# A second scan stage of its own: the step-size chain in SBUF, the sums by pairs of states, the output projection later

### What does this kernel compute?

```python
def step(h, inp):                       # 16 states per channel
    u_t, dt_t, B_t, C_t = inp
    h = jnp.exp(dt_t[..., None] * A) * h + (dt_t * u_t)[..., None] * B_t[:, None, :]
    y_t = jnp.einsum('bds,bs->bd', h, C_t)
    return (h, y_t)
...
xz = x @ in_w;  u, z = jnp.split(xz, 2, axis=-1)
uc = jax.nn.silu(conv(u) + cb)
dt = jax.nn.softplus(dt_r @ dt_w + dt_b)
y = selective_scan(uc, dt, A, Bm, Cm, Dp)      # includes + u * Dp
y = y * jax.nn.silu(z)
return y @ out_w
```

### Which lines change?

The m1 stage gets its own functions; the m2 stage keeps the old ones. The two PSUM banks are used as one of 1024 columns (`pp`), so most pieces that were done in two halves are one instruction on VectorE and ScalarE. The step-size chain has a new SBUF tile `poly`, and its last product writes `dt` straight to SBUF, where ScalarE had copied it from PSUM. TensorE's order is now the same for each pair of states w: the spread of B for state 2w+2, the sums of pair w-2, and one group of the front or the tail. The z projection's halves use two different row halves of the array. The output projection of an item moves from slots 6 and 7 of the next item to its end, and the residual addition to the item after that. GpSimd's states are the odd ones from 3 to 15 where they were 1 to 13, its product stands ahead of the next input term, and the input of the item after next (`block_in`) stands behind pair 6. The core of the diff:

```diff
--- before.py
+++ after.py
+POOL_1 = (3, 5, 7, 9, 11, 13, 15)
+DVE_1 = tuple(s for s in range(NS) if s not in POOL_1)
...
+            poly = sb("poly", [P, L], to=st)
+            wout = [sb(f"wout{p}", [P, C], to=st) for p in range(2)]
...
+        pp = psum[:, 6:8, :]
+        pp_flat = pp.rearrange("p a b -> p (a b)")
...
+                def product(q, k):
+                    pool.wait_ge(ph.scan, NS * q.n + 2 * k + 2)
+                    pool.wait_ge(ph.c_in[k % 2], 16 * (4 * q.n + k // 2 + 1))
+                    item, before = last_user(RING_OF, q.par, k)
+                    wait(pool, ph.ysum, NS // 2 * (q.n + item) + before + 1)
+                    nc.gpsimd.tensor_tensor(prod[RING_OF[q.par][k]][:], hst[RING_OF[q.par][k]][:], c_sb[k % 2][:], ALU.mult).then_inc(ph.prod, 1)
...
+                def body(q, first, left):
+                    if first:
+                        block_in(q)
+                        block_in(q + 1)
+                        input_term(q, 0)
+                    for k in range(NS // 2):
+                        product(q, k)
+                        if k + 1 < NP:
+                            input_term(q, k + 1)
+                        if k == 6 and left > 1:
+                            block_in(q + 2)
+                        if k == 7 and left > 0:
+                            input_term(q + 1, 0)
...
+                def exp_part(m):
+                    act.wait_ge(ph.dt_ev, m.n + 1)
+                    nc.scalar.activation(expx, absx, ACT.Exp, scale=-1.0).then_inc(ph.ex, 1)
+                    act.wait_ge(ph.ex, m.n + 1)
+                    nc.scalar.activation(poly[:], expx, ACT.Square, bias=half_b).then_inc(ph.sqk, 1)
...
+                def front(m, w):
+                    if w == 1:
+                        z_out(m)
+                    if w == 2:
+                        x_out(m, 0)
+                    if w == 4:
+                        x_out(m, 1)
+                        silus(m)
+                    if w == 5:
+                        dt_out(m)
+                        exp_part(m)
+                    if w == 6:
+                        bc_out(m)
+                        log_part(m)
+                def body(q, first, left):
+                    if first:
+                        for m in (q, q + 1):
+                            square_in(m)
+                            scale_out(m)
+                        for w in range(NS // 2):
+                            front(q, w)
+                        decay_sb(q, 0)
+                        decay_sb(q, 1)
+                    for w in range(NS // 2):
+                        if w > 0:
+                            decay_ps(q, 2 * w + 1)
+                        if w < 7:
+                            decay_sb(q, 2 * w + 2)
+                        if left > 0:
+                            front(q + 1, w)
+                        if w == 3 and left > 1:
+                            square_in(q + 2)
+                        if w == 7 and left > 1:
+                            scale_out(q + 2)
+                    if left > 0:
+                        decay_sb(q + 1, 0)
+                        decay_sb(q + 1, 1)
...
+                def sum_pair(q, k):
+                    pe.wait_ge(ph.prod, NS // 2 * q.n + k + 1)
+                    for h in range(2):
+                        for j in range(2):
+                            i = nc.tensor.matmul(ypsum[:, h, :], ident[:], prod[RING_OF[q.par][k]][:, j, HALVES[h]],
+                                                 start=False, stop=(k == NS // 2 - 1 and j == 1))
+                    i.then_inc(ph.ysum, 1)
...
+                def project_z(m, scales, residuals):
+                    w, x = wpre[m.par], xp[m.par]
+                    pe.wait_ge(ph.xp, m.n + 1)
+                    pe.wait_ge((ph.wpre0, ph.wpre1)[m.par], 16 * (m.half + 1))
+                    pe.wait_ge((ph.shift0, ph.shift1)[m.par], 16 * (m.half + 1))
+                    pe.wait_ge(ph.sc_ev, scales)
+                    pe.wait_ge(ph.post_ev, up + residuals)
+                    for h in range(2):
+                        rows_h = HALF[h]
+                        i = nc.tensor.matmul(pp[:, h, :], w[rows_h, W_Z:W_Z + DI], x[rows_h, 4 + h + h * HL:4 + h + (h + 1) * HL],
+                                             start=True, stop=True)
+                    i.then_inc(ph.z_mm, 1)
...
+                def project_out(m, fronts, scales):
+                    pe.wait_ge(ph.yz, m.n + 1)
+                    pe.wait_ge((ph.wout0, ph.wout1)[m.par], 16 * (m.half + 1))
+                    pe.wait_ge(ph.bc_ev, fronts)
+                    pe.wait_ge(ph.sc_ev, scales)
+                    pe.wait_ge(ph.post_ev, up + m.n)
+                    for h in range(2):
+                        i = nc.tensor.matmul(pp[0:C, h, :], wout[m.par][:, :], y1[:, HALVES[h]], start=True, stop=True)
+                    i.then_inc(ph.post_mm, 1)
+                def body(q, first, left):
+                    second = q.k is None and q.c == 1
+                    if first:
+                        scale(q, 0)
+                        scale(q + 1, 0)
+                        project_z(q, 2, 0)
+                        for h in range(2):
+                            project_x(q, h)
+                        project_dt(q)
+                        project_bc(q)
+                        spread_b(q, 0)
+                        spread_b(q, 1)
+                    for w in range(NS // 2):
+                        if w < 7:
+                            spread_b(q, 2 * w + 2)
+                        elif left > 0:
+                            spread_b(q + 1, 0)
+                        if w == 2:
+                            skip_term(q)
+                        if w >= 2:
+                            sum_pair(q, w - 2)
+                        elif not first:
+                            sum_pair(q + -1, w + 6)
+                        if left > 0:
+                            if w == 0:
+                                project_z(q + 1, (q + 2).n, 0 if first or second else q.n - 1)
+                            if w == 1:
+                                project_x(q + 1, 0)
+                            if w == 3:
+                                project_x(q + 1, 1)
+                            if w == 4:
+                                project_dt(q + 1)
+                            if w == 5:
+                                project_bc(q + 1)
+                            if w == 7:
+                                spread_b(q + 1, 1)
+                        if w == 6 and left > 1:
+                            scale(q + 2, (q + 2).n)
+                        if w == 7 and not first:
+                            project_out(q + -1, (q + 2).n if left > 0 else ph.items, (q + 3).n if left > 1 else ph.items)
+                    if left == 0:
+                        for k in (6, 7):
+                            sum_pair(q, k)
+                        project_out(q, ph.items, ph.items)
...
+                def step_size(m, j):
+                    if j == 0:
+                        dve.wait_ge(ph.sqk, m.n + 1)
+                        nc.vector.scalar_tensor_tensor(out=poly[:], in0=poly[:], scalar=REST, in1=expx, op0=ALU.add,
+                                                       op1=ALU.mult).then_inc(ph.poly, 1)
+                    if j == 1:
+                        dve.wait_ge(ph.poly, 3 * m.n + 1)
+                        nc.vector.scalar_tensor_tensor(out=poly[:], in0=expx, scalar=-ROOT, in1=poly[:], op0=ALU.add,
+                                                       op1=ALU.mult).then_inc(ph.poly, 1)
+                    if j == 2:
+                        dve.wait_ge(ph.poly, 3 * m.n + 2)
+                        dve.wait_ge(ph.ln, m.n + 1)
+                        nc.vector.scalar_tensor_tensor(out=poly[:], in0=poly[:], scalar=-0.25, in1=logs, op0=ALU.mult,
+                                                       op1=ALU.max).then_inc(ph.poly, 1)
+                    if j == 3:
+                        dve.wait_ge(ph.poly, 3 * m.n + 3)
+                        nc.vector.tensor_tensor(dt[m.par][:], relu, poly[:], ALU.add).then_inc(ph.dt, 1)
+                    if j == 4:
+                        dve.wait_ge(ph.dt, m.n + 1)
+                        wait(dve, ph.pdbu, NP * (m.n - 1))
+                        nc.vector.tensor_tensor(dtu[m.par][:], us[m.par][:, 0, :], dt[m.par][:], ALU.mult).then_inc(ph.dtu, 1)
+                def residual(m):
+                    r = R[:, bass.ds(m.image * L, L)]
+                    dve.wait_ge(ph.post_mm, m.n + 1)
+                    nc.vector.tensor_tensor(r, r, pp_flat[0:C, :], ALU.add).then_inc(ph.post_ev, 1)
+                early = {12: 0, 14: 2}
+                late = {12: 1, 14: 3, 15: 4}
+                def body(q, first, left):
+                    second = q.k is None and q.c == 1
+                    if first:
+                        for j in range(5):
```

(234 more changed lines are left out.)

50 lines of the change are left out of this document (added).

### What does the profiler show before the change?

One profiled execution on the slowest core, in us unless ns is written; L12 is line 12 of the kernel. 1 busy time (PEld: TensorE's weight loads), 2 busy tenths in 40 slices (PEclk: granted clock), 3 DMA queues, 4 the chain that ended last, 5 costly groups with the idle time before them and its releaser, 6 DMA issues. The chain is left out here.

```text
span 4682.8 us, 40849 instructions
## 1 busy us (share of the span) xinstructions
PE 4121.8 (88%) x10016; PEld 1443.2 (31%) x10016; DVE 3772.8 (81%) x2998; ACT 2457.8 (52%) x2772; POOL 3502.6 (75%) x1079
## 2 busy tenths in 40 slices
PE   3899898998699999999999999999999999997888
PEld 1333333332233333333333333333333333332222
DVE  4888888886288888888888888888888888893555
ACT  2444444442455556555555555655555555544665
POOL 2888788885288888888988888888888888980000
PEclk8999999997599999999999999999999999997999
DMA  5555555554255655555555555555555555552222
GB/s 157 202 196 202 204 201 196 194 196 138 75 204 208 217 209 207 209 214 213 207 212 210 207 209 209 204 208 214 209 210 208 208 207 216 209 197 84 91 94 89
DMA packets 184767, 882.86 MB, mean 189 GB/s; under 512 B 24112, under 2 KB 32688, under 8 KB 118672
## 3 DMA queue, kind: packets, MB, share of 16 engines
q1 hardware_dynamic: 184720, 882.31, 52.4%
HBM read 845.87 MB, written 17.50 MB: 184 GB/s over the span
## 5 line engine op out<-in xcount | busy, mean ns | idle before, releaser
L595 POOL TENSOR_TENSOR prod<-hst,c_sb 128x2048 f32<-128x2048 f32 x512 | 2314.7, 4521 | 372.3 <-PE psum L987 238.0
L987 PE MATMUL psum<-prod,ident 128*128 128x512 f32 x4096 | 1985.0, 627 | 3.4 <-POOL prod L595 3.4
L1298 DVE TENSOR_TENSOR_SCAN hst<-dA,psum 128x1024 f32<-128x1024 f32 x576 | 1316.2, 2285 | 72.4 <-DVE psum L1277 49.0
L987 PEld LDWEIGHTS psum<-prod,ident 128*128 128x128 f32 x4096 | 784.3, 199 | 1183.4 <-issue 1103.5
L587 POOL TENSOR_TENSOR dbu<-dtu,dbu 128x1024 f32<-128x1024 f32 x448 | 1056.7, 2359 | 119.3 <-DVE dtu L1329 114.5
L1298 DVE TENSOR_TENSOR_SCAN hst<-psum,dbu 128x1024 f32<-128x1024 f32 x448 | 1019.2, 2275 | 13.6 <-POOL dbu L587 13.3
L1277 DVE TENSOR_TENSOR psum<-dtu,psum 128x1024 f32<-128x1024 f32 x576 | 701.6, 1218 | 230.9 <-PE psum L969 230.9
L1005 PE MATMUL psum<-xin,wpre 128*128 128x512 f32 (+1 forms) x960 | 521.0, 653 | 55.9 <-DMA wpre<-w_m 23.6
L699 ACT ACTIVATE psum<-dt,wpost 128x1024 f32<-128x1024 f32 x336 | 375.3, 1117 | 314.9 <-DVE hst L1298 314.0
L685 ACT ACTIVATE dA<-dt,wpost 128x1024 f32<-128x1024 f32 x432 | 491.2, 1137 | 8.5 <-ACT dt L788 8.4
L969 PE MATMUL psum<-rows,ident 32*128 32x512 f32 x1152 | 345.8, 678 | 149.2 <-DVE hst L1298 149.1
(11 more groups left out here) (159 smaller groups left out, 3341.3 us busy)
## 6 DMA issues: line engine op xcount, KB each, us to landing
c_sb<-bc_scratch SPq DMA_DIRECT2D x512, 1024.0 KB, 4.6
dbu<-bc_scratch SPq DMA_DIRECT2D x448, 512.0 KB, 5.4
gsp<-g_scratch SPq DMA_DIRECT2D x64, 512.0 KB, 3.7
xin<-xin SPq DMA_DIRECT2D x64, 255.8 KB, 5.2
wpre<-w_m SPq DMA_DIRECT2D x48, 322.0 KB, 4.9
wpre<-w_m SPq DMA_DIRECT2D x16, 386.0 KB, 5.0
wpost<-v_m SPq DMA_DIRECT2D x48, 104.0 KB, 4.4
bc_scratch<-rows SPq DMA_DIRECT2D x32, 128.0 KB, 2.5
```

The costliest lines, as they stand in the source:

```text
L595: nc.gpsimd.tensor_tensor(prod[RING_OF[q.par][k]][:], hst[RING_OF[q.par][k]][:], c_sb[k % 2][:], ALU.mult).then_inc(ph.prod, 1)
L987: i = nc.tensor.matmul(ypsum[:, h, :], ident[:], prod[RING_OF[q.par][k]][:, j, h * HL:(h + 1) * HL], start=False, stop=(k == NS // 2 - 1 a ...
L1298: nc.vector.tensor_tensor_scan(hst[RING_OF[q.par][s // 2]][:, s % 2, :], decay, term, 0.0, ALU.mult, ALU.add).then_inc(ph.scan, 1)
```

### How long did it take before?

| | |
|---|---|
| median of 3 runs | 4688.98 us (4688.47 to 4689.36) |
| profiled execution | 4684.63 us, span 4682.8 us |
| busy over the span | PE 4121.8 us (88%), DVE 3772.8 (81%), POOL 3502.6 (75%), ACT 2457.8 (52%) |
| in the window 1985 to 2046 us (m1) | PE 55.45 of 61.00 us, DVE 54.28, POOL 53.42, ACT 35.78; granted TensorE clock 0.97 |
| DMA share, same window | 0.56 |

### Did it help?

New time over old: 1.0533, so slower.

The changed kernel takes 4934.76 us (median of four runs, 4923.08 to 4959.97) where the kernel before takes 4688.73 us beside it: a ratio of 1.0533 with a 95% interval of 1.0488 to 1.0579, 246 us slower. The profiled execution has a span of 4923.9 us.

A forecast was written before the change was run, and what follows sets the result against it. No single engine bounds the m1 stage; engines wait for each other. From 61.2 us per item, GpSimd's 61.1 us under the lock plus some waiting gave 63.3 us: 48 x 2.1 = 100 us more, 4790 us, range 4560 to 4900 us.

The forecast's parts named there:

- The exclusion itself: m1 stage: five step-size VectorE instructions with two SBUF operands exclude GpSimd's multiplications; likelier than not, slower by over 0.2% at 0.64.
- Who pays, and how the sum was made: m1 stage: GpSimd loses 5 x 1.22 = 6.1 us per item, giving 61.1 us without waits; VectorE waits near 2 us each.
- The gain of the new order: m1 stage: spread first, sums behind it; takes most of 3.7 us per item off GpSimd's wait, alone giving about 57.5 us.
- The saving from merged halves: m1 stage, VectorE: merging half-width instructions saves perhaps 0.5 us per item.
- The way to the other side: Both engines read SBUF side by side at full speed: 4514 us, or about 4560 us; faster by over 0.2% at 0.30.

### Why was the prediction right in direction and too small?

The main cause of the measured 246 us is that VectorE's five step-size instructions per item got both operands from SBUF, and such an instruction does not run while GpSimd multiplies out of SBUF. With one operand of each put in PSUM, their width, place and output kept, the kernel took 4591.9 us in place of 4934.8 us; it then waits for the PSUM bank too, and the step size is not the real one. With the chain alone moved to SBUF in the kernel before, that kernel took 5160.6 us in place of 4684.6 us.

A period below is the time from one item to the next in the m1 stage, which has 48 items: 61.2 us before, 66.5 us after the change, 59.7 us after the change with the PSUM operands.

- **The exclusion itself, that these instructions and GpSimd's shut each other out, forecast as likelier than not: right.** The five instructions take 13.4 us per item with two SBUF operands and 6.0 us with one.
- **Who pays, and how the sum was made: wrong, and the first step that failed.** The prediction let GpSimd lose 5 x 1.22 = 6.1 us, took 61.1 us of GpSimd work as the new floor, and added 2.2 us of waiting for a period of 63.3 us. GpSimd's instructions grew by only 8 x 0.086 + 7 x 0.108 + 0.30 = 1.7 us per item (4.605 against 4.519 us, 2.461 against 2.353, 2.666 against 2.363, with and without the conflict). VectorE paid: 13.4 - 6.0 = 7.4 us per item, 1.5 us for each instruction. The prediction had a VectorE wait near 2 us each and then left it out of the sum. VectorE issues in order, and the next scan, for which the three other engines wait, stands behind the blocked instruction; so VectorE's delay goes into the period almost whole. 59.7 + 7.4 = 67.1 us against 66.5 us measured. That the forecast loss of 63.3 - 57.5 = 5.8 us lies near the measured 6.8 us is luck, as it was summed on the wrong engine.
- **The gain of the new order: right in sign, mis-sized, and the larger part of the miss.** The prediction had 3.7 us per item less, from 61.2 to 57.5 us: it wrote that the order takes most of GpSimd's 3.7 us wait for TensorE's sums, and then took off all of it. Without the conflict the period was 59.7 us, 1.5 us less. GpSimd's wait for the sums fell from 37.2 to 21.3 us over about ten items, not to nothing. Its wait for the next input's scale grew from 11.7 us (nine times) to 22.9 us (ten times): TensorE now makes the scale at pair 6 and ScalarE at pair 7, and `block_in`, which needs it, stands right behind GpSimd's product of pair 6. VectorE's wait for ScalarE's square grew from 13.2 to 19.3 us. That these took the rest of the gain was not tested alone.
- **The saving from merged halves**, 0.5 us per item by the prediction, was about that: VectorE was busy for 534.27 of 600 us before and 541.71 of 600 us in the changed kernel with the PSUM operands, which is 54.5 and 53.9 us per item. It was no term of the prediction's sum.
- **The way to the other side**, both engines reading side by side and about 4514 us, did not come. Even without the conflict the kernel took 4592 us.

The two mis-sized terms pushed the same way. Forecast: 3.7 us gained and 5.8 us lost per item, 2.1 us net. Measured: 1.5 us gained and 6.8 us lost, 5.3 us net. Of the 3.2 us between them 2.2 us are the gain and 1.0 us the loss.

The Trainium skill, "SBUF — State Buffer", section "SBUF: two separate sides", says that VectorE and GpSimd share a pair of SBUF ports under an exclusive lock, taken whole for one instruction by whichever starts first, and that a VectorE instruction with two SBUF inputs contends with a GpSimd one that reads SBUF. The runs agree: an instruction of 128x1024 took 4.79 us when it started inside a GpSimd product of 4.51 us, 1.19 us while GpSimd was idle, and 1.22 us beside a busy GpSimd with one operand in PSUM.

### What carries over to other kernels?

Where GpSimd is busy for most of the time, count for every VectorE instruction how many of its operands come from SBUF. A PSUM bank as the place of a chain of VectorE instructions may be there to keep one operand out of SBUF, so freeing it can have a price: here 476 us for the move of the chain alone. Price such a conflict on the engine that waits, at the wait until the other's instruction ends, and then ask what stands behind it in program order. A busy engine in the page can be a waiting one: compare the mean of a group with that of the same width elsewhere.

### What did the runs show of the hardware that was not expected?

**A waiting VectorE instruction mostly goes next, but it can be passed by a second GpSimd instruction.** In the changed kernel's m1 stage there were 69 cases in which GpSimd had its next instruction ready when the one that VectorE waited for ended. In 64 of them VectorE's instruction went first, as here. The columns are start in us, length in us, engine and line, VectorE first and then GpSimd:

```profile
2099.52 2.03 DVE L1822 SCALAR_TENSOR_TENSOR poly<-poly,raw 128x1024 f32<-128x1024 f32 x1 [1.93 <-ACT poly L1080]
...
2098.09 2.39 POOL L741 TENSOR_TENSOR dbu<-dtu,dbu 128x1024 f32<-128x1024 f32 x1
2100.41 5.51 POOL L749 TENSOR_TENSOR prod<-hst,c_sb 128x2048 f32<-128x2048 f32 x1
```

VectorE's instruction ended 1.07 us after the multiplication (2101.55 against 2100.48 us), and the product behind took 5.51 us where it takes 4.52 us: GpSimd paid the 1.0 us. In the other five cases VectorE's instruction was passed. At 2031.62 us the same instruction started inside a product, waited out the product and the multiplication behind it, and took 6.47 us; the longest of the 48 took 8.80 us, passed by two instructions. That length came three times, and each time the item lasted 71.7 us, where the mean is 66.5 us. What decides between the two cases stays open. The four runs of the changed kernel spread over 37 us and those of the kernel before over 4 us; whether the number of such cases makes this is not shown.

**The conflict also cost TensorE clock.** In one item of the changed kernel TensorE waited 7.76 us for a scan, and the eight passes of the next sum took 5.98 us at a mean granted clock of 0.61 (1 is 2.4 GHz); ten us later, in the same item, they took 3.70 us at 1.00. The rows below give 2000 to 2600 us of the kernel before, the changed kernel, and the changed kernel with the PSUM operands. The columns are the stretch and its length, the busy us and number of instructions of PE, PEld (TensorE's weight loads), DVE, ACT and POOL, then the granted clock, the DMA share and GB/s:

```profile
2000.00:2600.00 600.00, 545.80 (x1287) 193.50 (x1288) 534.27 (x370) 351.13 (x392) 533.11 (x157) 0.97 0.57 210
2000.00:2600.00 600.00, 509.35 (x1179) 188.20 (x1180) 549.74 (x286) 301.65 (x286) 500.52 (x144) 0.91 0.52 191
2000.00:2600.00 600.00, 552.32 (x1320) 204.67 (x1319) 541.71 (x320) 336.79 (x321) 543.84 (x161) 0.95 0.59 215
```

The mean granted clock was 0.97, 0.91 and 0.95, so the changed kernel spent a larger part of the time at 1.2 in place of 2.4 GHz. How much of the 6.8 us this makes was not separated.
